# A blockwise GRU whose first reset products are loaded, with 71 routed tiles and the last guess made by rows

### What is the reference?

```python
s = sigmoid(x @ router_w.T + t_bias); idx = top_k(s + router_bias, 2)
shared = (silu(x @ sw1.T) * (x @ sw3.T)) @ sw2.T
routed = sum over the two experts e of gate_e * gelu(x @ rw1[e].T) @ rw2[e].T
x = x + (shared + routed) / 3
# GRU, h0 = 0, per batch row; vz, vr, vh come from cond
z = sigmoid(x_t @ W_z + h @ U_z + vz)
r = sigmoid(x_t @ W_r + h @ U_r + vr)
hh = tanh(x_t @ W + (r * h) @ U + vh)
h = (1 - z) * h + z * hh          # stored for every t
out = x + h
```

### What does the change do?

The routed stage has 71 tiles in place of 72. The stage of the shares also makes the product of the first guess and its reset gate and stores it in 16 bits; turn 0 of the GRU loads it and makes no reset gate. RESETS goes from (0, 2, 3, 4, 5) to (1, 3, 4, 5). The last tile's guess is made in four rows (blocks of 128 of the 512 features), each with its own tanh, product, scan and reset product. The first chunk's shares of Z and C and its guesses are fetched while the last tile of the shares is computed; ScalarE copies those shares into the first banks. The waits for the last stores move from the end of that stage into the GRU. The low parts of the U-weights are made after tile 4, not after the last one. In the GRU, the additions of x, the differences of the last turns, and the sums of squares stand in other turns. Buffers move so that they outlive the stage.

```diff
-SLOTS = B * T * TOP_K // ROWS + E
+SLOTS = B * T * TOP_K // ROWS + E - 1
-RESETS = (0, 2, 3, 4, 5)
+RESETS = (1, 3, 4, 5)
...
 # stage of the shares, SyncE
+                    sp.wait_ge(rh_guessed, passed(i + 1))
+                    sp.dma_start(g.guess_rh[i].rearrange("q p k t -> p k q t"), rh0).then_inc(guess_stored, 16)
+                def load_first():
+                    sp.wait_ge(stored, 3 * 16 * (TILES // B + 2))
+                    sp.wait_ge(guess_stored, GUESS_STORES * 16 * (TILES // B + 1))
+                    for b in range(B):
+                        i = b * TILES // B
+                        sp.dma_start(g.first_share[b], g.shares[i, 0, :, Z:C + 1]).then_inc(g.first_loaded[b], 16)
+                        sp.dma_start(g.guess_in[b], g.guess[i, 0]).then_inc(g.guess_loaded[b], 16)
+                        sp.dma_start(g.guess_rh_in[b], g.guess_rh[i, 0]).then_inc(g.guess_loaded[b], 16)
...
-                sp.wait_ge(stored, 3 * 16 * (TILES + 1))
-                sp.wait_ge(guess_stored, 16 * PER_TILE * TILES)
 # stage of the shares, ScalarE
+                def bend_row(m):
+                    if m < 0:
+                        return
+                    n = 2 * KD + m
+                    act.wait_ge(kept_v if n % 2 else kept_a, each * last_tile + n // 2 + 4)
+                    nc.scalar.activation(timed(gain0)[:, m], by_time(shares[:, :, C])[:, m], ACT.Tanh).then_inc(gates_done, 1)
...
                                 act.wait_ge(guessed, i)
+                                act.wait_ge(guess_stored, GUESS_STORES * 16 * i)
+                            nc.scalar.activation(rh0, by_time(shares[:, :, R]), ACT.Sigmoid).then_inc(reset_done, 1)
                             nc.scalar.activation(z0, by_time(shares[:, :, Z]), ACT.Sigmoid).then_inc(gates_done, 1)
...
-                for c in range(3):
-                    act.wait_ge(rest_done, c + 4)
-                    nc.scalar.activation(g.u_lo[:, c, :, :], u_raw[c], ACT.Copy, scale=LOW)
+                    if i == TILES // 2:
+                        for c in range(3):
+                            act.wait_ge(rest_done, c + 4)
+                            nc.scalar.activation(g.u_lo[:, c, :, :], u_raw[c], ACT.Copy, scale=LOW)
 # stage of the shares, VectorE
+                    dve.wait_ge(reset_done, i + 1)
+                    dve.wait_ge(guessed, i + 1)
+                    nc.vector.tensor_tensor(rh0, rh0, guess[:, :, 0:TILE].rearrange("p k (q t) -> p k q t", t=CH),
+                                            ALU.mult).then_inc(rh_guessed, 1)
+                def guess_row(k):
+                    i = last_tile
+                    dve.wait_ge(gates_done, 3 * i + 2 + k + 1)
+                    nc.vector.tensor_tensor(timed(gain0)[:, k], z0[:, k], timed(gain0)[:, k], ALU.mult).then_inc(gain_done, 1)
...
+                    nc.vector.tensor_tensor_scan(guess[:, k], keep0[:, k], gain0[:, k], 0.0, ALU.mult, ALU.add
+                                                 ).then_inc(guessed, 1)
...
+                        if i == last_tile and n == 9:
+                            begin_last()
+                            guess_row(0)
...
-                guess_states(TILES - 1)
+                for k in range(1, KD):
+                    guess_row(k)
 # GRU, SyncE
-                    sp.dma_start(guess[b][:], guesses[b * CHUNKS]).then_inc(guess_loaded[b], 16)
+                sp.wait_ge(g.stored, 3 * 16 * (TILES + 1))
+                sp.wait_ge(g.guess_stored, GUESS_STORES * 16 * TILES)
...
+                        sp.dma_start(guess_rh[b][:], guesses_rh[b * CHUNKS + after_c]).then_inc(guess_loaded[b], 16)
 # GRU, TensorE
-                            step = rh16[b][:] if k <= EXACT else rh_step(b, k)
+                            step = guess_rh[b][:] if k == 0 else rh16[b][:] if k <= EXACT else rh_step(b, k)
...
                         total(0, Z, z_sum)
+                        if k == EXACT + 1:
+                            low(1, Z, n)
                         total(1, R, r_sum)
...
-                            low(1, Z, n)
...
+                    elif first:
+                        for b in streams:
+                            total(b, Z, z_sum)
+                            total(b, C, c_sum)
+                        for b in streams:
+                            seed(b, R)
+                        seed(0, Z)
...
-                    if k == 1 and followed:
+                    if k == 2 and followed:
                         turn_y(c)
 # GRU, ScalarE
+                    if k == EXACT + 1 and followed:
+                        square_steps(c - 1, EXACT + 3)
                     candidate(0)
...
                     if k == 0 and followed:
+                        square_steps(c - 1, EXACT + 1)
+                    if k == 1 and followed:
                         square_steps(c - 1, EXACT + 2)
-                    if k == 1 and followed:
+                    if k == EXACT + 1 and followed:
                         keep_y(c)
-                    if k == EXACT + 1 and followed:
-                        square_steps(c - 1, EXACT + 3)
...
-                    if k == TURNS - 1:
-                        square_steps(c, EXACT + 1)
...
+                for b in streams:
+                    act.wait_ge(g.first_loaded[b], 16)
+                    for gate in (Z, C):
+                        nc.scalar.activation(bank[b][gate][:], g.first_share[b][:, gate - Z], ACT.Copy
+                                             ).then_inc(first_seeded[b], 1)
                 all_chunks(act, turn)
-                square_steps(CHUNKS - 1, EXACT + 2)
                 keep_y(CHUNKS)
-                square_steps(CHUNKS - 1, EXACT + 3)
+                for k in range(1, FINE + 1):
+                    square_steps(CHUNKS - 1, EXACT + k)
                 square_change(CHUNKS)
 # GRU, VectorE
-                        if k == 0:
-                            nc.vector.tensor_tensor(rh16[b][:], r16[b][:], guess[b][:], ALU.mult).then_inc(rh_done[b], 1)
-                        elif k <= EXACT:
+                        if k <= EXACT:
...
-                    if k == 0 and followed:
+                    if k == 1 and followed:
                         add_x(c)
-                    if k == EXACT - 1 and followed:
+                    if k == EXACT and followed:
                         changed(c)
```

More of the change, by code:

```diff
@@ L88, in make_constants, with again @@
                             pattern=[[1, P]], channel_multiplier=-1).then_inc(g.made, 1)
-def again(g, semaphore):
-    g.spent.append(semaphore)
+def again(spent, semaphore):
+    spent.append(semaphore)
     return semaphore
@@ L667 @@
 ROWS_CLEARED = MOVING
+CLEARED = -(-SLOTS // ROWS_CLEARED) * ROWS_CLEARED
 def turned_weights(nc, g, seat, views, loaded, hi_at, lo_at, base_stored):
@@ L766, in _ @@
                             sp.dma_start(c_bias[0:1, c, :], biases[c].rearrange("(a n) -> a n", a=1)).then_inc(c_loaded, 16)
+                for semaphore in g.spent_after:
+                    sp.sem_clear(semaphore)
                 sp.wait_ge(x_turned, SLOTS)
@@ L779, in _ @@
                 for q in range(RING):
-                    pool.wait_ge(stored[q], 16 * (SLOTS // RING))
+                    pool.wait_ge(stored[q], 16 * len(range(q, SLOTS, RING)))
                 pool.wait_ge(h_turned, SLOTS)
@@ L949, in _ @@
                                                    of_first[:, a, :], ALU.mult, ALU.add)
+GUESS_STORES = PER_TILE + 1
 MIX_AT, MADE_AT = (2, 3, 6, 7), (5, 5, 7, 9)
@@ L968, in input_shares @@
         x_hi, x_lo = [hid, sb("x_hi1", [P, KD, TILE], F32R)], [sb(f"x_lo{q}", [P, KD, TILE], F32R) for q in range(2)]
[L969 to L972, removed]
+        shares, guess = g.shares_kept, g.guess_kept
+        z0, rh0 = [x_cols[:, HELD - 1, 2 * n:2 * n + 2].bitcast(F16).rearrange("p s q -> p (s q)").rearrange(
+            "p (k q t) -> p k q t", k=KD, q=PER_TILE) for n in range(2)]
+        keep0, gain0 = [sb(n, [P, KD, TILE + 2], F16) for n in ("keep0", "gain0")]
         by_time = lambda t: t.rearrange("p q k t -> p k q t")
@@ L985, in input_shares @@
         kept_a, kept_v = sem("kept_a"), sem("kept_v")
-        stored = sem("stored")
-        gates_done = sem("gates_done")
+        stored, guess_stored = g.stored, g.guess_stored
+        gates_done, reset_done, rh_guessed = sem("gates_done"), sem("reset_done"), sem("rh_guessed")
         cleared, gain_done, begun, guessed = sem("cleared"), sem("gain_done"), sem("begun"), sem("guessed")
-        guess_stored = sem("guess_stored")
         by_block = lambda w: w.rearrange("(k p) n -> p k n", p=P)
@@ L992, in input_shares @@
         each = len(blocks) // 2
+        last_tile = TILES - 1
+        passed = lambda i: i + (KD if i == TILES else 0) - (i == TILES)
         with nc.Block() as block:
@@ L1012, in _ @@
                         sp.dma_start(base, g.shared[i + 1]).then_inc(base_loaded, 16)
+                    else:
+                        load_first()
```

(79 more changed lines are left out.)

12 lines of the change are left out of this document (6 added, 6 removed).

### What did one profiled run look like?

One profiled execution on the slowest core, in us unless ns is written; L12 is line 12 of the kernel. 1 busy time (PEld: TensorE's weight loads), 2 busy tenths in 40 slices (PEclk: granted clock), 3 DMA queues, 4 the chain that ended last, 5 costly groups with the idle time before them and its releaser, 6 DMA issues. The chain is left out here.

```text
span 2098.6 us, 42840 instructions
## 1 busy us (share of the span) xinstructions
PE 1913.1 (91%) x17215; PEld 1634.9 (78%) x17215; DVE 1236.0 (59%) x2053; ACT 970.7 (46%) x1660; POOL 192.9 (9%) x244
## 2 busy tenths in 40 slices
PE   6899999999998999959989968888888888888887
PEld 5688888888877888828868848888888888888886
DVE  5562323323245555544555438888888888888887
ACT  5410111101134555522433336777777777777777
POOL 0037400000000111131312000000000000000000
PEclk9999999999999999979999979999999999999999
DMA  7587611001125444455756431111111111111111
GB/s 275 189 320 251 228 40 40 30 11 40 41 81 192 154 154 154 142 201 200 243 181 213 175 126 37 56 55 55 55 55 55 55 55 55 55 55 55 55 55 65
DMA packets 122663, 238.91 MB, mean 114 GB/s; under 512 B 26053, under 2 KB 59077, under 8 KB 116698
## 3 DMA queue, kind: packets, MB, share of 16 engines
q1 hardware_dynamic: 104026, 177.02, 24.6%
q0 software_dynamic: 18560, 60.83, 8.1%
HBM read 126.66 MB, written 111.15 MB: 113 GB/s over the span
## 5 line engine op out<-in xcount | busy, mean ns | idle before, releaser
L1317 PE MATMUL gate_b<-steps,u_hi 128*128 128x128 f16 x4096 | 255.0, 220 | 63.5 <-DVE steps L1624 59.3
L1317 PEld LDWEIGHTS gate_b<-steps,u_hi 128*128 128x128 f16 x4096 | 229.8, 98 | 87.9 <-DVE steps L1624 74.7
L1546 DVE TENSOR_TENSOR_SCAN h_b<-keep_b,gain_b 128x520 f32<-128x520 f32 (+1 forms) x224 | 278.2, 1242 | 15.4 <-DVE gain_b L1605 2.9
L619 DVE TENSOR_TENSOR work<-work,sh_factor 128x512 f32<-128x512 f32 x64 | 44.0, 688 | 348.1 <-PE sh_factor L415 328.2
L466 ACT ACTIVATE work<-sh_up 128x512 f32<-128x512 f32 x64 | 38.3, 599 | 446.5 <-PE sh_up L415 446.5
L1317 PE MATMUL gate_b<-h_b,u_hi 128*128 128x128 f16 x2560 | 164.0, 219 | 21.5 <-DVE h_b L1546 19.9
L1317 PEld LDWEIGHTS gate_b<-h_b,u_hi 128*128 128x128 f16 x2560 | 148.5, 97 | 35.7 <-DVE h_b L1546 31.3
L1476 ACT ACTIVATE cand_b<-gate_b 128x512 f32<-128x512 f32 (+1 forms) x224 | 133.9, 598 | 81.5 <-PE gate_b L1317 79.7
L1065 PE MATMUL in_bank<-in_x_lo,w_hi 128*128 128x512 f32 x384 | 153.5, 400 | 0.0
L1317 PE MATMUL gate_b<-rh_b,u_hi 128*128 128x128 f16 x2048 | 136.0, 220 | 1.1
L1317 PEld LDWEIGHTS gate_b<-rh_b,u_hi 128*128 128x128 f16 x2048 | 116.6, 98 | 15.7 <-issue 7.9
(11 more groups left out here) (248 smaller groups left out, 4397.4 us busy)
## 6 DMA issues: line engine op xcount, KB each, us to landing
share_in_b<-input_shares SPq DMA_DIRECT2D x34, 768.0 KB, 4.8
input_shares<-in_shares SPq DMA_DIRECT2D x24, 1024.0 KB, 4.0
x_sorted<-work SPq DMA_DIRECT2D x1, 18432.0 KB, 48.0
x_cols<-x_sorted SPq DMA_DIRECT2D x72, 256.0 KB, 2.6
routed_rows<-x_cols POOLq DMA_DIRECT2D x72, 256.0 KB, 2.4
work<-in_x_dram SPq DMA_DIRECT2D x8, 1024.0 KB, 5.8
work<-in_x_dram POOLq DMA_DIRECT2D x32, 256.0 KB, 3.1
shared_t<-x_cols SPq DMA_DIRECT2D x8, 1024.0 KB, 5.1
```

The source lines that it names most:

```text
L1317: ins = nc.tensor.matmul(to[:, m, :], weights[:, k, m * P:(m + 1) * P], columns[:, k, :], start=False, stop=m == KD - 1 and k == KD - 1, s ...
L1546: return nc.vector.tensor_tensor_scan(flat(to), flat(keep), flat(gain), 0.0, ALU.mult, ALU.add)
```

### What were the times without the change?

| | |
|---|---|
| median of 3 runs | 2100.35 us (2098.59 to 2102.38) |
| profiled execution | 2100.28 us, span 2098.6 us |
| PE busy | 1913.1 us, 91%, 17215 instructions |
| DVE busy | 1236.0 us, 59% |
| ACT busy | 970.7 us, 46% |
| mean granted clock of TensorE | 0.977 |
| stage of the shares ends | 1236 us |
| GRU, first product to last | 1250 to 2087 us |

### What was predicted before the run?

TensorE and a chain through ScalarE and VectorE were taken to share the GRU's bound. Savings of 33 + 13 + 3.5 less costs of 5.6 and 4.2 gave 39.7 us: 2100.4 to 2061 us, 8 in 10 between 2047 and 2076.

### Did it help?

New time over old: 0.9866, so faster.

The changed kernel takes 2072.48 us (median of 4 runs, 2070.41 to 2076.36) against 2101.36 us for the kernel before in the same comparison: a ratio of 0.9866, 95% interval 0.9848 to 0.9885. It is 28.9 us, 1.4%, faster. The forecast was 2061 us with a range of 2047 to 2076.

The account below looks back on a forecast made before the run.

Parts of the forecast that it names:

- The direction and the mechanism: GRU turns 0 to 2 run almost packed on TensorE, so dropping a reset product shortens the chunk; faster by over 0.2%: 0.95.
- The gain per chunk: GRU: 2.5 us of TensorE saved per chunk, some given back by moved operations; 2.2 us for 15 chunks, 33 us.
- The loss in the stage of the shares: Shares stage: the new 1.90 us sigmoid ahead of the next tile's split costs 0.8 us in 7 tiles, 5.6 us.
- The start of the GRU: Between the shares' last product and the GRU's first: of a 23 us gap, about 13 us are saved.
- The routed tile: Routed stage: one tile less saves 3.45 us, by the spacing of two tiles' first transposes.
- The end: Kernel's end: three sums of squares instead of one stand behind the last y, costing 4.2 us.
- The strongest way to the other side: GRU turns 1 to 3 bound by VectorE, chunks 1.3 us longer, split stalls 13 us: near 2121 us; slower: 0.03.

### Why was the prediction right, and which terms were mis-sized?

The main cause of the outcome is the reset product that left the chunk. With one reset gate and its products put back, and all else as changed, the kernel took 2101.09 us, the time of the kernel before (ratio 0.9998, interval 0.9989 to 1.0008): putting it back costs 28.6 us, as much as the whole measured gain of 28.9 us. In the two traces 24.8 us of this lie in 15 chunks and 2.8 us in the first chunk; 1.5 us lie ahead of the GRU, where the two kernels are the same, and are spread between profiles. The other parts of the change cancel: against the kernel before, the kernel with the product put back gained 11.0 us between the shares and the GRU and 1.1 us in the chunks, and lost 7.6 us up to the last eviction of the shares and 3.6 us at the end.

- **The direction and the mechanism held.** The prediction said that turns 0 to 2 are almost packed on TensorE, so that a product taken out of them shortens the chunk. They fell from 20.31 to 17.94 us (1.67 us of that is the product, for they took 19.61 us with it put back), while turns 3 to 6, where TensorE waits for VectorE, did not get shorter (31.95 to 32.60 us). The time of 2072.48 us lies within the range of 2047 to 2076 us, 11.5 us above the forecast of 2061 us.

- **The gain per chunk was mis-sized, and its parts more than their sum.** The prediction took TensorE's saving for 2.5 us a chunk, charged 0.3 us for the operations that moved to other turns, and so put 2.2 us on each of 15 chunks, 33 us. It was 1.73 us, 25.9 us.
  - The saving by the reset product is 1.7 us and not 2.5: 1.67 us by the run with it put back. Its work is 2.4 us, but without it TensorE waits 0.41 and 0.26 us at the states of turns 2 and 3.
  - The new places cost 0.80 us and not 0.3: with the additions of x, the turning of y, the differences and the sums of squares left in their old turns, the chunk was 49.72 us against 50.52 us. Three quarters of it, 0.59 us, is one sum of squares of 2.1 us that ScalarE does in turn 4 ahead of the first candidate. With it alone moved behind, the usual chunk fell from 50.52 to 49.93 us and the kernel took 2065.41 us. With the subtraction of the last turn's states alone put back from turn 3 to turn 2, the chunk was 50.40 us and the kernel 2071.46 us, no measurable difference. The prediction named both operations and did not divide the price between them.
  - A gain that the prediction did not name made up for much of this. The change also moves one product of Z with the low parts of the U-weights, in turn 4, to where TensorE had waited 0.65 us. With the small operations in their old turns the chunk was 2.53 us shorter than in the kernel before, and 0.81 us of that lie in this stretch of turn 4. The other 1.72 us are the reset product's, near the 1.67 us above. Then 1.72 + 0.81 - 0.80 = 1.73 us. That the term of 2.2 us is not further off is luck. The 0.81 us are read from traces; no run changed this order alone. How much of it is left in the changed kernel, where the sum of squares holds up the same candidate, is not shown.

- **The loss in the stage of the shares was mis-sized by half.** The prediction saw that the new sigmoid of 1.9 us delays the split of the next tile by 0.8 us more than there was room for, and charged 5.6 us in 7 tiles. The stage became 11.2 us longer. With the sigmoid behind the split the kernel took 2065.61 us, 6.9 us less, and the stage 7.5 us less, so that term was only somewhat small. The missing part is the new product on VectorE, 1.23 us, ahead of the next tile's blocks, for which TensorE then waits 0.3 to 0.4 us in most tiles. With both moved the kernel took 2062.89 us, the tile period fell from 36.91 to 35.20 us, and the stage took 312.75 us, where it was 312.90 us before the change. The prediction had no term for VectorE there.

- **The added stores cost nothing that could be found.** Packets under 512 B rose from 26053 to 43110 in the whole kernel, yet with all of them in place, and the two operations moved, the tile period went back to that of the kernel before. The Trainium skill, DMA: Bandwidth & Descriptors, section Specifications, puts the smallest transfer that keeps the line rate at 512 B. No run here measured the rate of these transfers alone. From 1144 to 1184 us, in this stage, the busy share of the transfer engines rose from 0.60 to 0.69 and still left room.

- **The start of the GRU** was put at 13 us saved; the gap between the last eviction of the shares and the first product fell from 22.84 to 11.85 us, 11.0 us. The first chunk became 2.7 us shorter, and all of that is its own reset product, for with the product put back it took 52.86 us, where it was 52.82 us before. The 2 us missing in the gap seem to be SyncE's: it issued the last five stores from 1240.10 to 1243.45 us, VectorE was done at 1240.6, and the barrier stood behind the stores. This was read from the trace; no run took those issues away.

- **The routed tile** was put at 3.5 us. Up to the first block of the shares 5.2 us were saved between the two traces (914.53 to 909.35 us), but in seven traces with 71 tiles that block stands between 909.35 and 912.39 us. The surplus lies within this spread, and the term is neither confirmed nor refuted more closely.

- **The end** was put at 4.2 us lost, and 3.6 us were lost to the three sums of squares that stand in line behind the last y. With the sums in their old places that stretch was 3.5 us shorter.

- **The strongest way to the other side** supposed that turns 1 to 3 become bound by VectorE and chunks longer than before. TensorE's waits at the states of turns 2 and 3 are only 0.41 and 0.26 us, and chunks became shorter. Its 13 us for the stage of the shares, though, came nearer to the measured 11.2 us than the 5.6 us of the forecast.

### What carries over to other kernels?

Price an operation that moves by what stands behind it in its engine's line at that place, not by the engine's busy share: a 2.1 us sum of squares on a ScalarE that was busy 47% of the time cost 0.59 us in each chunk because the next tanh was on the path, and 1.9 and 1.2 us operations cost 1.6 us in each tile. Bookkeeping that nobody waits for belongs behind the last operation of the turn that someone waits for. Where a stretch is packed on one engine, work removed from it counts only until the next wait opens: 2.4 us of work taken out of each chunk were worth 1.7 us, and 0.7 us came back as waits. And look for work that can stand in a wait: one product moved there, by the traces, shortened turn 4 by 0.81 us.

### What did the runs show of the hardware that was not expected?

A steady chunk is repeated to 0.02 us or so in most profiles (52.24 and 52.26 us in turn before the change), so that a change of 0.12 us in a chunk can be read from one trace (50.40 against 50.52 us, with the two subtractions put back) although the kernel's time, 2071.46 us against 2072.48 us, does not show it. The stretch ahead of the GRU is not so steady: among traces of the same code there, its last eviction stands between 1232.95 and 1236.73 us.

The scan over 128x520 elements took 1.24 us with 16-bit operands and with 32-bit ones, while the product over 128x512 took 0.42 us in 16 bits and 0.69 us in 32 bits. The half-width format of turns 0 to 2 makes these products cheaper, and not the scan, the longest operation of VectorE in a turn.
